# Masks of node groups in the weighted pass: by ScalarE as max(0, 1 - |group - a|), formerly by a VectorE comparison

### What is the reference?

```python
def _L2_gnn_ref(feat, weight, W_self, b_self, W_neigh, b_neigh, src, dst):
    msg = feat[src] * weight[:, None]
    neigh_sum = jax.ops.segment_sum(msg, dst, num_segments=n)
    deg = jax.ops.segment_sum(jnp.ones_like(weight), dst, num_segments=n)
    h_neigh = neigh_sum / jnp.maximum(deg, 1.0)[:, None]
    return feat @ W_self.T + b_self + (h_neigh @ W_neigh.T + b_neigh)
```

### What does the change do?

The comparison leaves VectorE. ScalarE makes each mask by ten activations (absolute value of the group row plus a per-partition bias, the negated number of one group) and one activation over all ten (Relu of one minus that). It does so at the end of its step s, behind the copy of s-1, for the mask of s+3. The first three masks come ahead of the loop.

```diff
-        grp_id = sb("group_ids", [P, JA, P], f16)
+        grp_neg = sb("negated_group_ids", [P, JA])
...
-            nc.gpsimd.iota(grp_id[:, :, :], [[1, JA], [0, P]], base=0, channel_multiplier=JA, **loose)
+            nc.gpsimd.iota(grp_neg[:, :], [[-1, JA]], base=0, channel_multiplier=-JA, **loose)
...
         @block.scalar
+            def mask_groups(q, c, n):
+                if n not in BY_PRODUCT[q]:
+                    return
+                act.wait_ge(s_grl[n // KD], 16 * (product_loads(q) + c + 1))
+                since(act, s_pgt, products_until(q, c, n - 1) if n else products_until(q, c, 0) - (K - 1 in BY_PRODUCT[q]))
+                for a in range(JA):
+                    last = nc.scalar.activation(masks[:, n % 2, a, :], grows[:, n, :], ACT.Abs, bias=grp_neg[:, a:a + 1])
+                last.then_inc(s_dst, 1)
+                act.wait_ge(s_dst, products_until(q, c, n + 1))
+                nc.scalar.activation(masks[:, n % 2, :, :], masks[:, n % 2, :, :], ACT.Relu, bias=ones[:, 0:1],
+                                     scale=-1.0).then_inc(s_msk, 1)
...
             def edge_pass(q):
                 lag = 3 if q == MLP else 1
+                if BY_PRODUCT[q]:
+                    act.wait_ge(s_x3p, sum(len(BY_PRODUCT[o]) > 0 for o in range(1, q + 1)))
+                    for n in range(3):
+                        mask_groups(q, 0, n)
...
+                    if live(0):
+                        s1, c1, n1, there = place(s, c, n, 3)
+                        if there:
+                            mask_groups(q, c1, n1)
-                eights(act, step, lag)
+                eights(act, step, lag, tail=1)
...
         @block.vector
-            def mask_groups(q, s, c, n):
-                if n not in BY_PRODUCT[q]:
-                    return
-                h = n // KD
-                dve.wait_ge(s_grl[h], 16 * (product_loads(q) + c + 1))
-                since(dve, s_pgt, products_until(q, c, n - 1) if n else products_until(q, c, 0) - (K - 1 in BY_PRODUCT[q]))
-                v.tensor_tensor(masks[:, n % 2, :, :], grows[:, n, :].unsqueeze(1).to_broadcast([P, JA, P]),
-                                grp_id[:, :, :], ALU.is_equal).then_inc(s_msk, 1)
...
                     if live(0):
-                        for ahead, work in ((1, pick_nodes), (3, mask_groups)):
-                            s1, c1, n1, there = place(s, c, n, ahead)
-                            if there:
-                                work(q, s1, c1, n1)
+                        s1, c1, n1, there = place(s, c, n, 1)
+                        if there:
+                            pick_nodes(q, s1, c1, n1)
```

More of the change, by code:

```diff
@@ L301, in gnn_kernel @@
         s_x3p = sem("table_rows_split")
+        s_dst = sem("node_groups_subtracted")
         s_msk = sem("node_groups_masked")
@@ L1278, in edge_pass @@
                     split_table(q)
[L1279 to L1282, removed]
+                    pick_nodes(q, 0, 0, 0)
                 link(v.memset(scn[:, 1, SH - 1:SH], 0.0))
```

### Where does the old version spend its time?

One profiled execution on the slowest core, in us unless ns is written; L12 is line 12 of the kernel. 1 busy time (PEld: TensorE's weight loads), 2 busy tenths in 40 slices (PEclk: granted clock), 3 DMA queues, 4 the chain that ended last, 5 costly groups with the idle time before them and its releaser, 6 DMA issues.

```text
span 10766.9 us, 122041 instructions
## 1 busy us (share of the span) xinstructions
PE 4788.3 (44%) x31058; PEld 3598.9 (33%) x31058; DVE 4234.4 (39%) x8620; ACT 1861.1 (17%) x5090; POOL 6570.6 (61%) x6391
## 2 busy tenths in 40 slices
PE   3788455555555447777777411111112321111111
PEld 2677344444444435555555211111111111111110
DVE  7899544444444454444444211112112121112112
ACT  0677222222222200000000100000000100000000
POOL 8343466666666546666666466666666566666666
PEclk9999655555555678998889655555555655555555
DMA  6000133333333212222222222222222222222222
GB/s 260 22 15 15 38 87 87 87 87 88 86 88 86 81 42 65 64 65 65 64 65 65 80 58 58 55 57 59 57 56 58 86 60 54 57 58 57 58 57 56
DMA packets 491879, 728.06 MB, mean 68 GB/s; under 512 B 143187, under 2 KB 206035, under 8 KB 488932
## 3 DMA queue, kind: packets, MB, share of 16 engines
q0 software_dynamic: 204288, 216.96, 10.9%
q1 hardware_dynamic: 159948, 245.16, 7.2%
q10 hardware_dynamic: 127584, 265.22, 6.4%
HBM read 421.77 MB, written 305.03 MB: 68 GB/s over the span
## 4 chain that ended last, share of the span: by engine, by line
another core or an unknown queue 37%; issue 22%; PE 19%; DVE 11%; ACT 3%; POOL 3%; DVEq 2%; DMA 1%; SPq 1%; ACTq 1%; POOLq 0%
PE ps L1672 7%; PE ps L1736 2%; DVE scn L1328 2%; PE ps L1581 2%; PE ps L1704 2%; PE ps L1548 1%; POOL big L723 1%; PE ps L1553 1%; DVE shared L1308 1%; DVE idx L1293 1%; DVE picked_nodes L1267 1%; DMA flags<-keep_and_type_rows 1%; ACT shared L914 1%; PE ps L1647 1%
## 5 line engine op out<-in xcount | busy, mean ns | idle before, releaser
L776 POOL DMA_INDIRECT gat<-typed_table,idx x3128 | 2993.1, 957 | 1601.5 <-issue 924.7
L776 POOL DMA_INDIRECT gat<-node_table,idx x2835 | 2741.4, 967 | 1785.0 <-issue 827.9
L1736 PE MATMUL ps<-ident,scn 128*128 128x128 f32 x3136 | 938.6, 395 | 3566.2 <-DVE scn L1328 2386.3
L1328 DVE TENSOR_TENSOR_SCAN scn<-flags,scn,ps 128x256 f32<-128x256 bf16 x1176 | 874.9, 744 | 3532.2 <-remote 2997.5
L1736 PEld LDWEIGHTS ps<-ident,scn 128*128 128x128 f32 x3136 | 567.3, 226 | 3867.0 <-issue 3850.3
L863 ACT COPY dmp<-ps 128x256 f32<-128x256 f32 x1568 | 586.8, 374 | 6309.4 <-remote 3943.7
L1672 PE MATMUL ps<-big 128*128 128x320 bf16 x8820 | 1460.8, 321 | 147.8 <-issue 77.2
L1672 PEld LDWEIGHTS ps<-big 128*128 128x128 bf16 x8820 | 916.2, 105 | 555.6 <-issue 177.4
L1704 PE MATMUL ps<-ident,gat 128*128 128x128 f32 x3136 | 884.1, 378 | 427.9 <-DVE gat L1298 288.2
L1721 PE MATMUL ps<-shared,bd_w 128*128 128x256 f32 x784 | 443.3, 667 | 1050.0 <-ACT wgt_inv L857 519.4
L1704 PEld LDWEIGHTS ps<-ident,gat 128*128 128x128 f32 x3136 | 525.4, 192 | 550.0 <-issue 498.0
(11 more groups left out here) (287 smaller groups left out, 6094.9 us busy)
## 6 DMA issues: line engine op xcount, KB each, us to landing
scan_rows<-dmp ACTq DMA_DIRECT2D x784, 256.0 KB
flags<-keep_and_type_rows SPq DMA_DIRECT2D x980, 128.0 KB
spread_table<-tsl ACTq DMA_DIRECT2D x101, 576.0 KB, 15.8
shared<-spread_table SPq DMA_DIRECT2D x196, 288.0 KB
gat<-typed_table,idx POOLq DMA_INDIRECT x3128
gat<-node_table,idx POOLq DMA_INDIRECT x2835
typed_table<-shared SPq DMA_DIRECT2D x20, 1280.0 KB
group_rows<-node_group_rows SPq DMA_DIRECT2D x98, 128.0 KB
```

What stands on the lines that cost most here:

```text
L776: nc.gpsimd.indirect_dma_start(gat[:, k, g // ST, g % ST, :], None, table[:, :], bass.IndirectOffsetOnAxis(ap=idx[:, k, g:g + 1], axis=0)) ...
L1328: v.tensor_tensor_scan(scn[:, 1 - b, :], kept, values, scn[:, b, SH - 1:SH], ALU.mult, op).then_inc(s_scan, 1)
L1736: last = nc.tensor.transpose(bank(2 + b1)[:, g * P:g * P + P], by_edge(scn[:, b1, :], g), ident[:, :])
```

### What were the times without the change?

| what | value |
|---|---|
| time, median of 3 runs | 10776.31 us (10772.41 to 10778.16) |
| the profiled execution's own time | 10768.7 us |
| its span in the profile | 10766.9 us |
| granted TensorE clock, mean of the span | 0.654 |
| TensorE busy | 4788.3 us (44%) |
| VectorE busy | 4234.4 us (39%) |
| ScalarE busy | 1861.1 us (17%) |
| GpSimd busy | 6570.6 us (61%) |
| masks made (line 1257) | 294, from 3902.4 to 5928.2 us of the span |
| in 4500 to 5900 us: TensorE, VectorE, ScalarE, GpSimd busy | 1090.60, 642.34, 99.71, 854.95 us |
| granted TensorE clock in 4500 to 5900 us | 0.90 |

### What was expected?

TensorE was taken as the bound where masks are made; waits in series made 46.8 us a trip against 41.7, 5.1 us x 49 = 250 us more, mostly hiding VectorE's relief: 11020 us, range 10780 to 11380.

### Faster or slower?

The kernel now needs 6.4% more time.

| | before | after |
|---|---|---|
| time, median | 10775.32 us (10764.74 to 10799.89, 8 runs) | 11464.31 us (11454.04 to 11493.17, 8 runs) |
| ratio to before, 95% interval | | 1.064 (1.0627 to 1.0653) |
| span of the profiled execution | 10766.9 us | 11448.8 us |
| masks made, first start to last | 3902.4 to 5928.2 us | 3895.4 to 6607.6 us |
| in 4500 to 5900 us: TensorE busy | 1090.60 us | 893.30 us |

What follows compares the result with a forecast made beforehand.

Steps and rivals of the forecast that it cites:

- a ring of waits: Where masks are made, copy, mask and next first half follow in series: 6.7 us; 46.8 us a trip against 41.7.
- The length of a mask: ScalarE's ten Abs, some 2.1 us overlapped, and Relu over 1280 elements, 1.3 us: 3.4 us a mask (2.4 to 4.3).
- The first half of a product: TensorE's 15 product matmuls at 166 ns each: 2.2 to 2.5 us, taken as 2.5 us in the ring.
- a lower clock: Longer TensorE gaps might lower its clock and lengthen the halves of products; no size given.
- Two steps of a trip without a product: Two steps per trip of eight superchunks with only a second half and transposes, 3.3 us each.
- VectorE's relief: 0.81 us of comparison per mask off VectorE, 240 us over 294 masks, of which perhaps 60 to 100 us count.
- The other side: Activations overlap to about 2.4 us, the mask fits behind the second half: 10690 us; faster by over 0.2%: chance 0.13.

### Why was the prediction right in its mechanism and wrong in its size?

The forecast was 11020 us, in a range of 10780 to 11380; the kernel took 11464.31 us. The direction and the cause held, the size did not: 244 us were forecast as the loss, and 689 us were measured.

**The main cause, right.** The forecast rested on a ring of waits, and that is the cause of the loss. The change put each mask on it: TensorE's transpose back of the scan comes behind the first half of a product, ScalarE's copy behind that transpose, the mask behind the copy, and the next product's first half behind the mask. TensorE waited 857.0 us for masks, in 281 waits, where the kernel before had 69.4 us in two. With the mask moved ahead of the copy, and nothing else changed, the kernel took 10847.13 us, 58 us over its own runs of before (10789.40), so the order made 631 of the 689 us. With the same activations in the same place but written where nobody waits for them, the kernel took 10800.32 us, 0.12% over its own runs of before: ScalarE's load isn't the cause. With five of the ten Abs activations (absolute value of group row minus group number) taken off each mask 519 us came back.

**The length of a mask, wrong.** This is the step with most of the miss. The prediction had 3.4 us (2.4 to 4.3) for the ten Abs and the Relu over all ten groups: 0.30 us for an activation over 128 elements, a good part of it overlapped. Measured were 3.04 us for ten Abs and 1.36 for Relu, 4.43 us with the gap between them: each Abs lasts 391 ns, and they start 0.31 us apart. The prediction extrapolated from copies and an activation without a bias. A per-partition bias adds time, and the kernel before shows it: out of PSUM a copy of 256 elements took 374 ns and an activation of the same shape with a bias 461 ns, while from the other on-chip memory, SBUF, an activation without a bias took 417 ns and a copy 411. So some 81 to 87 ns go to the bias and not to the kind of instruction. Eleven times that would be 0.9 to 0.96 us a mask, an estimate, and the mask was 1.03 us longer than forecast. The groups, in the kernel before:

```profile
L863 ACT COPY dmp<-ps 128x256 f32<-128x256 f32 x1568 | 586.8, 374 | 6309.4 <-remote 3943.7 <-PE ps L1736 1407.1 <-issue 933.5
...
L855 ACT ACTIVATE shared<-ps,eb 128x256 f32<-128x256 f32 x392 | 180.8, 461 | 566.6 <-remote 530.3 <-issue 34.4 <-PE ps L1725 1.8
L849 ACT ACTIVATE shared<-shared 128x256 f32<-128x256 f32 x392 | 163.4, 417 | 895.0 <-DVE shared L1312 586.1 <-issue 308.9
```

The Trainium skill, "ScalarE: Activation LUTs", section "What ACT_TABLE_LOAD costs", gives about 280 ns + 0.833 ns per element with a pointer bias and an overlap of about 93 ns between neighbours. An estimate by that page is 387 ns for an Abs and 0.29 us from one start to the next; the trace is close to it with 391 ns and 0.31 us.

**The first half of a product, undersized.** The prediction took 2.5 us throughout, from the mean of all product matmuls (166 ns), and named a lower clock as a risk without a term. After the change 67 of the 151 first halves that begin in 4500 to 5900 us took over 3 us, 3.99 on average, and the others 2.21; the mean is 3.00 us. One that took 4.18 us had a granted clock of 0.50, the lower level of 1.2 GHz; ahead of it TensorE had done two transposes in 4.9 us. 51 of the 67 are the first product behind a step without one. The kernel before had slow first halves too, 67 of 201 over 3 us and 2.90 us on average, part of that waiting inside the half; so they are no effect of the change alone, but now they lie on the ring.

**The issue of the dump, missed.** ScalarE also issues the DMA that writes the scans of two superchunks. Where that issue stands between the copy and the mask, the mask begins 1.00 us after the copy's start and not 0.27, in two of the six masks of a trip (eight superchunks).

The terms nearly close. Per mask 7.8 us were forecast (46.8 us for six) and 9.27 measured (151 masks in 1400 us). The mask adds 1.03 us, the slow halves 0.50, the dump's issue 0.73 x 2/6 = 0.24. Two steps of a trip without a product had been put at 3.3 us each and add 2.6 (about 9.8 us between masks instead of 7.2), which gives 0.24 back. The sum is 1.53 for 1.47 us missed. This is worked out from one trace and not tested term by term. Over 294 masks the longer mask is 303 us, which from 11020 makes some 11320, still in the range; the slow halves, 147 us, carry the time out of it.

**VectorE's relief, wrong by size.** The prediction put 60 to 100 us on taking the comparison off VectorE. With the comparison shortened to a quarter of its time and nothing moved to ScalarE the kernel gained 13 us, 0.14% (0.04 to 0.23%). Of the 176 us saved, 134 reappeared as idle time of VectorE ahead of its next pick of nodes out of a product. So there was next to nothing to win, whatever ScalarE took. The forecast let the ring hide this relief and gave it hardly a term in its sum, so the sum suffered little.

**The other side, rightly doubted.** The prediction's way to a faster kernel needed a mask of some 2.4 us. Even at 2.96 us, with five Abs, the kernel was 1.6% slower than before.

With the mask ahead of the copy 0.45% of loss remains. Its trace has 163.1 us of waits for masks, but 72.6 of them are one wait ahead of the loop, of which the kernel before had 67.5 us too; the other 60 come to 90.5 us. And 63 of its 195 first halves in 4500 to 5900 us still took over 3 us. What makes the remaining loss wasn't tested.

### What carries over to other kernels?

An idle engine is not a free engine. Work moved to it begins only behind what its own stream of instructions waits for, here the copy that waits for TensorE, so follow the ring: whom does the new work wait for through the instruction in front of it, and who waits for it? Put it ahead of a wait that it doesn't need; here that one move was worth 631 of 689 us. Before an engine is relieved of work, cut that work short in place and look whether the time falls; here a cut of 176 us brought 13.

### What did the runs show of the hardware?

- A per-partition bias goes with 81 to 87 ns more for a ScalarE instruction (461 against 374 ns at 256 elements out of PSUM, of which the kind of instruction makes 6 at most by 417 against 411 ns in SBUF). Ten small activations and one over all ten groups take 4.43 us for what VectorE did in one comparison of 0.82 us. In these traces VectorE writes 1280 columns in 816 ns (0.64 ns each), and ScalarE's Relu takes 1364 ns for as many.
- 15 product matmuls took 2.21 us at a granted clock of 1.00 and 4.18 us at 0.50, after 4.9 us in which TensorE did two transposes. The mean granted clock of the stretch, 0.87 against 0.90, shows little of where this happens: the kernel before had such slow halves too, but its TensorE did not wait for a mask ahead of them.
- ScalarE busy at 943.46 of 1400 us, beside VectorE and TensorE at their pace of before, slowed the kernel by 0.12%: in this case the engines' use of on-chip memory at the same time cost no more than that.
